# C rows of a state-space scan: spread over the partitions by transfers from device memory in place of matmuls and copies

## The chip, the cores and the metric

One Trainium2 chip, all 8 of its cores, one program. Each core computes 128 of the 8 x 128 output rows (two sequences of 512 positions, four tiles of 128 each); the cores don't exchange data. The metric is device time in microseconds of the slowest core. Each core has five engines with an instruction stream of their own: TensorE (PE, matmuls into PSUM), VectorE (DVE), ScalarE (ACT), GpSimd (POOL) and SyncE (SP, which here issues all DMA transfers). An engine runs its stream in order; between engines only semaphores set an order, and all of them are written out by hand.

## The reference

Six blocks with residuals: a Mamba-like mixer, a cross attention with SiLU weights, a mixture of experts, a linear attention, a softmax cross attention, and a second choice of experts. The change lies in the first, the mixer:

```
ssm_in = x_conv @ W_xproj.T
dt_raw, B_ssm, C_ssm = ssm_in[..., :1], ssm_in[..., 1:17], ssm_in[..., 17:]     # 16 states
delta = softplus(dt_raw @ W_dt.T + b_dt)
deltaA = exp(delta[..., None] * A)
deltaB_u = delta[..., None] * B_ssm[:, :, None, :] * x_conv[..., None]
def step(h, inp):
    dA, dBu, c = inp
    h = dA * h + dBu
    y = einsum('bds,bs->bd', h, c)          # sum over the states of h times C
    return h, y
```

## The kernel before

Channels lie on the 128 partitions (256 channels in two halves, `DH`), positions along the free dimension, in `NB` = 2 blocks of 256 positions (`S`). The 16 states are taken two at a time: p = 0..15 numbers the pairs, p // 8 is the block, and 2 * (p % 8) + k the state.

Ahead of the loop over p, `steps(b)` on PE leaves the B and C rows of block b in rows 0 to 31 of a PSUM bank (B in 0 to 15, C in 16 to 31), three times over. `high_part`, `less_high`, `middle_parts` and `low_parts` (L615 to L629, L1041) split them into three bf16 parts in `parts`, so that one bf16 matmul with a one-column selector can copy a row exactly to all 128 partitions: `spread` (L1374), which puts the two rows of a pair into a PSUM bank with two matmuls.

For a pair p the engines do this:

- PE: `rows_b(p)` spreads B, `rows_c(p)` spreads C into the one bank `C_BANK`. `gather(p)` (L1415) adds the weighted states up in PSUM with identity matmuls of `hc` (four matmul records of 128x512 f32 to a pair).
- ACT: `decay(p, 0)`, `decay(p, 1)` (L1114) write exp(delta A) into PSUM; `rows_c(p)` (L1125) copies the C rows from PSUM to one of two buffers `cbc` in SBUF, as POOL reads no PSUM.
- DVE: `enter(p)` (L688) multiplies the B rows by delta u into `dbu`; `scan(p, k)` (L699) runs the recurrence into `hst`, two instructions for each state.
- POOL: `weigh(p)` (L472) multiplies `hst` by `cbc` into one of two buffers `hc`. It waits for the scans of the pair, for the C rows, and for `gather(p - 2)`, which frees its buffer.

The order on each stream matters here. PE in iteration p (L1487) runs: a `soft_unit` where p is 4, 5, 6, 8 or 11 to 15 (work for the softmax attention, put here to fill PE); `rows_b(p + 2)`; `rows_c(p + 1)`; some single steps; and `gather(p - 1)` last. So `rows_b(p + 3)`, one iteration on, stands behind `gather(p)`. DVE in iteration p (L729) runs `enter(p + 1)`, then the two scans of pair p. ACT (L1154) runs both decays, then `rows_c(p)`, then single steps. POOL has its first `weigh` behind a wait for both blocks' `du` (L470).

SP (L366) issues the loads of x and all weights in one go, then waits for `xk_low` (POOL, L438) and issues 32 small transfers that lay the split keys out in slots (`kz` and `kz_last`, L382 to L387), then 16 of the queries (`q_slots`, L388 to L392) as these come, and the output. `scores` (L1515), the first step after the loop on PE, waits for all of the slots of block 0.

Of the kernel before, what the change touches and what calls it, by code (L numbers as in the profile page):

```python
# [16 lines left out]
F32 = mybir.dt.float32  # L17
# [9 lines left out]
P = 128  # L27
SEQ = 512
TILES = SEQ // P
NB = 2  # L30
S = SEQ // NB
# [49 lines left out]
BC_BANK = (3, 7)  # L81
GATE_BANK = 4
B_BANK = (0, 6)
C_BANK = 1
DA_BANK = (2, 3)
Y_BANK = (4, 5)
MIX_BANK = 4
# [67 lines left out]
def build(nc, x_d, valid_d, mask_d, maskr_d, pack_d, out_d):  # L155

    with ExitStack() as ctx:
# [45 lines left out]
                                              ("absu", "expu", "lnu", "relu_u", "delta", "du"))  # L203
        dbu = sb("dbu", [P, 2, 2, DH, S])
        hst = sb("hst", [P, NS, DH, S])
        cbc = sb("cbc", [P, 2, 2, S])
        hc = sb("hc", [P, 2, 2, DH, S])
        yg = sb("yg", [P, DH, S])
        rest = yg
# [1 line left out]
        def room(buffer, at, *shape):  # L211
# [65 lines left out]
            zeroed parts_zeroed kz_zeroed rest_ready part_middle sq_term consts mv_ready var_ready rstd_ready shift_ready xn_ready xt_psum xt_ready res  # L277
            wconv_ready rows_psum taps_added aexp acol_ready conv_psum z_psum xc_ready xcm_ready zs_ready
            ssm_psum dt_psum part_hi parts_ready relu_ready exp_ready soft_ready small_ready lr_ready du_ready delta_ready
            b_psum c_psum da_ready c_ready dbu_ready h_ready hc_ready first_hc_ready last_hc_ready y_added  # L280
            yg_ready mix_out keep_ready
            xm_ready0 xm_ready1
            xk_full xk_high xk_rest xk_middle xk_low xk_slots xq_full xq_high xq_rest xq_middle xq_low xq_slots0 xq_slots1
# [52 lines left out]
        def normalise(n, eng, ops):  # L336
# [9 lines left out]
            ops.tensor_tensor(prob[:, at:at + k, 0:P], prob[:, at:at + k, 0:P], over.to_broadcast([P, k, P]),  # L346
                              ALU.mult).then_inc(s["weights_ready%d" % (n >= POOL_WEIGHTS)], 1)

        def weighed(eng, n):

            if n in SHARED_UNITS:
                eng.wait_ge(s["share_weighed"], SHARED_UNITS.index(n) + 1)
            else:
                eng.wait_ge(s["weighed"], 4 * (VECTOR_UNITS.index(n) + 1))
# [11 lines left out]
        @block.sync  # L366
        def _(sp):

            xv = x_d.rearrange("(t p) d -> p t d", p=P)
            for b in range(NB):  # L370
                sp.dma_start(x_res[:, b * TT:(b + 1) * TT, :], xv[:, b * TT:(b + 1) * TT, :]).then_inc(s["ld_x%d" % b], 16)
            for pk in ("first", "inner", "mixer", "xatt", "soft", "moe0", "linatt", "moe1"):
                sp.dma_start(w[pk]["all"][:, :], pack_d[pk]).then_inc(s["ld_" + pk], 16)
                if pk == "mixer":
                    sp.dma_start(valid[:, :], valid_d).then_inc(s["ld_valid"], 16)
                    sp.dma_start(mask_i[:, 0, :, :], mask_d).then_inc(s["ld_mask"], 16)
                    sp.dma_start(mask_i[:, 1, :, :], maskr_d).then_inc(s["ld_mask"], 16)


            sp.wait_ge(s["xk_low"], 1)  # L380
            sp.wait_ge(s["kz_zeroed"], 2)
            for slot, (_, k) in enumerate(SLOTS):  # L382
                for j in range(2):
                    at = SLOT * slot + HD * j
                    rows = slice(DK * j, DK * (j + 1))
                    sp.dma_start(kz[at:at + HD, j], kparts[rows, k, 0:P]).then_inc(s["xk_slots"], 16)
                    sp.dma_start(kz_last[at:at + HD, :, j, :], kparts[rows, k, P:KPAD]).then_inc(s["xk_slots"], 16)  # L387
            for b in range(NB):  # L388
                for slot, (q, _) in enumerate(SLOTS):
                    sp.wait_ge(s[("xq_high", "xq_middle", "xq_low")[q]], b + 1)  # L390
                    sp.dma_start(q_slots[SLOT * slot:SLOT * (slot + 1), b],
                                 qparts[:, b, q, :]).then_inc(s["xq_slots%d" % b], 16)  # L392

            sp.wait_ge(s["res"], at_res(5, 1))
            sp.dma_start(out_d, x_res[:, OWN, :]).then_inc(s["stored"], 16)
            sp.wait_ge(s["stored"], 16)

        @block.gpsimd
        def _(pool):
# [72 lines left out]
            def weigh(p):  # L472

                pool.wait_ge(s["h_ready"], 2 * p + 2)
                pool.wait_ge(s["c_ready"], p + 1)
                if p >= 2:
                    pool.wait_ge(s["y_added"], p - 1)
                i = p % PAIRS
                if p + 2 == NB * PAIRS:

                    for k in range(2):
                        nc.gpsimd.tensor_tensor(hc[:, p % 2, k], hst[:, 2 * i + k],
                                                cbc[:, p % 2, k:k + 1, :].to_broadcast([P, DH, S]),
                                                ALU.mult).then_inc(s["first_hc_ready" if k == 0 else "hc_ready"], 1)
                    return
                nc.gpsimd.tensor_tensor(hc[:, p % 2], hst[:, 2 * i:2 * i + 2],  # L486
                                        cbc[:, p % 2].rearrange("p k (o t) -> p k o t", o=1)
                                        .to_broadcast([P, 2, DH, S]), ALU.mult).then_inc(s["hc_ready"], 1)


# [50 lines left out]
        def _(dve):  # L541
# [72 lines left out]

            def less_high(b):  # L615
                dve.wait_ge(s["part_hi"], b + 1)
                v.tensor_tensor(rest[0:96, b, :], ps[0:96, BC_BANK[b], 0:S], parts[0:96, b, :],
                                ALU.subtract).then_inc(s["rest_ready"], 1)

# [136 lines left out]


            dve.wait_ge(s["h_ready"], 2 * NB * PAIRS)
            dve.wait_ge(s["c_ready"], NB * PAIRS)
            dve.wait_ge(s["y_added"], NB * PAIRS - 2)  # L760
            for k in range(2):
                v.tensor_tensor(hc[:, 1, k], hst[:, NS - 2 + k], cbc[:, 1, k:k + 1, :].to_broadcast([P, DH, S]),
                                ALU.mult).then_inc(s["last_hc_ready"], 1)
            gated(1)

# [247 lines left out]
        def _(act):  # L1013
# [27 lines left out]
            def high_part(b):  # L1041
                act.wait_ge(s["ssm_psum"], b + 1)
                a.copy(parts[0:96, b, :], ps[0:96, BC_BANK[b], 0:S]).then_inc(s["part_hi"], 1)

            def step_abs(b):
                act.wait_ge(s["dt_psum"], b + 1)
                for dh in range(DH):
                    ins = a.activation(absu[:, b, dh, :], ps[:, DT_BANK[b], 0:S], ACT.Abs, bias=m["bdt"][:, dh:dh + 1],
                                       scale=m["wdt"][:, dh:dh + 1])
                ins.then_inc(s["act_step"], 1)  # L1050
# [32 lines left out]
            step_square(0)  # L1083
            step_relu(0)
            step_log(0)
            act.wait_ge(s["consts"], 1)
            a.activation(acol[:, :, :], acol[:, :, :], ACT.Exp).then_inc(s["aexp"], 1)
            high_part(1)
            step_abs(1)
            step_exp(1)  # L1090
            step_square(1)
            act.wait_ge(s["ld_xatt"], 16)
            act.wait_ge(s["xk_psum"], 1)
            for to, signal in ((kparts[:, 0, :], "xk_high"), (k_rest[:, :], "xk_full")):
# [27 lines left out]
                                       scale=acol[:, dh, n:n + 1])  # L1122
                ins.then_inc(s["da_ready"], 1)

            def rows_c(p):  # L1125
                act.wait_ge(s["c_psum"], p + 1)
                if p >= 2:
                    act.wait_ge(s["hc_ready"], p - 1)
                a.copy(cbc[:, p % 2].rearrange("p k t -> p (k t)"), ps[:, C_BANK, :]).then_inc(s["c_ready"], 1)  # L1129

            def soft_unit(u):

                act.wait_ge(s["su_psum"], u + 1)
# [20 lines left out]
            for p in range(NB * PAIRS):  # L1154
                if p % PAIRS == 0:
                    act.wait_ge(s["delta_ready"], p // PAIRS + 1)
                decay(p, 0)
                decay(p, 1)
                rows_c(p)
                if p == 0:  # L1160
                    step_relu(1)
                    step_log(1)
                    middle_keys()
                if p in SOFT_AT:
                    soft_unit(SOFT_AT.index(p))
                if p == PAIRS + 2:
                    variances()
                if p == PAIRS + 3:
                    shifted()
                if p == PAIRS + 4:  # L1170
                    xt_copy(1, 0)
                if p == PAIRS + 5:
                    act.wait_ge(s["xq_psum"], 1)
                    for to, signal in ((qparts[:, 0, 0, :], "xq_high"), (q_rest[:, 0], "xq_full")):
                        a.activation(to, ps[:, SILU_Q_BANK[0], 0:S], ACT.Identity, bias=xa["bq"]).then_inc(s[signal], 1)
                if p == PAIRS + 6:
                    act.wait_ge(s["xq_rest"], 1)
                    a.copy(qparts[:, 0, 1, :], q_rest[:, 0]).then_inc(s["xq_middle"], 1)
# [135 lines left out]
        def _(pe):  # L1314
# [69 lines left out]
                    pe.wait_ge(s["dbu_ready"], p - 1)  # L1384
                spread(B_BANK[p % 2], p, 0, "b_psum")

            def rows_c(p):
                if p >= 1:
                    pe.wait_ge(s["c_ready"], p)
                spread(C_BANK, p, NS, "c_psum")  # L1390

            rows(0)
            gates(0)
            rows(1)
# [7 lines left out]
            pe.wait_ge(s["consts"], 1)  # L1402
            pe.wait_ge(s["parts_ready"], 1)
            rows_b(0)
            rows_c(0)
            rows_b(1)

            def silu_value_rows():
# [78 lines left out]
            for p in range(NB * PAIRS):  # L1487
# [4 lines left out]
                    pe.wait_ge(s["parts_ready"], NB)  # L1492
                if p + 2 < NB * PAIRS:
                    rows_b(p + 2)
                if p + 1 < NB * PAIRS:
                    rows_c(p + 1)
                if p == 0:
                    skipped(0)
                if p == 2:
# [15 lines left out]
            def scores(b, g):  # L1515

                if g == 0:
                    pe.wait_ge(s["xk_slots"], 16 * 4 * len(SLOTS))
                    pe.wait_ge(s["xq_slots%d" % b], 16 * len(SLOTS))
                    if b == 0:  # L1520

                        pe.wait_ge(s["dbu_ready"], NB * PAIRS)
                        pe.wait_ge(s["c_ready"], NB * PAIRS)
                        pe.wait_ge(s["h_ready"], 2 * NB * PAIRS)
                for i in range(3):
                    u = (b * G + g) * 3 + i
# [425 lines left out]
```

## Time and profile before

| | |
|---|---|
| time, median of 3 runs | 210.23 us (210.03 to 210.61) |
| the profiled execution's own time | 210.81 us |
| its span, first to last instruction, slowest core (core 2) | 208.8 us |
| spans of the 8 cores | 203.0 to 208.8 us |
| granted TensorE clock, mean of core 2 | 0.894 |
| busy share of the span: PE, DVE, ACT, POOL | 80%, 69%, 48%, 36% |
| instructions: PE, DVE, ACT, POOL | 898, 327, 251, 71 |
| DMA: mean rate over the span | 42 GB/s |

The busy shares are means over stages with different limits, so they don't tell what bounds the loop over p, which runs from about 25 to 99 us. The clock is a share of TensorE's full speed: 1.00 is 2.4 GHz, 0.50 is 1.2 GHz. Row numbers below (L486 and so on) are lines of the kernel before.

### The profile page before, as it was taken

The numbers are of one execution on the slowest core, as the hardware profiler recorded it, in microseconds if no ns is written. First come the engines' busy times: TensorE is split into PE (matmuls) and PEld (weight loads), VectorE is DVE, ScalarE is ACT, GpSimd is POOL, SyncE is SP. The second block draws the span as 40 slices with busy tenths as digits, with TensorE's granted clock in tenths as the row PEclk, the third lists the DMA queues.
The fourth block names the chain that finished last, engine by engine and source line by source line (L and its number), as shares of the span: only waits on it lengthen the run. The fifth ranks groups of instructions, "written<-read, shape, count | busy, mean of one in ns | idle before, by whom it ended". The sixth has DMA issues, their size and how long they took to land.

```text
span 208.8 us, 2756 instructions; the slowest of 8 cores (203.0 to 208.8 us)
## 1 busy us (share of the span) xinstructions
PE 167.4 (80%) x898; PEld 102.8 (49%) x898; DVE 143.7 (69%) x327; ACT 100.3 (48%) x251; POOL 74.8 (36%) x71
## 2 busy tenths in 40 slices
PE   7598161299978777999949898799599999995993
PEld 2486030145435353644424763265356797754951
DVE  6463999949999999986884449888940014359335
ACT  2139975335967629795721178017514431047200
POOL 2146012664574867474352008612520000117010
PEclk9799855569999996999976999999958999999799
DMA  6799910010000000012001300000000000000000
GB/s 76 234 332 332 342 65 16 16 20 16 0 0 0 0 0 0 3 47 57 0 0 27 77 0 2 3 0 2 0 0 3 0 0 3 0 0 0 3 0 13
DMA packets 6893, 8.81 MB, mean 42 GB/s; under 512 B 2912, under 2 KB 5728, under 8 KB 6624
## 3 DMA queue, kind: packets, MB, share of 16 engines
q1 hardware_dynamic: 6880, 8.65, 14.2%
q8 instruction: 7, 0.11, 0.2%
q14 instruction: 6, 0.05, 0.1%
HBM read 7.20 MB, written 0.07 MB: 35 GB/s over the span
## 4 chain that ended last, share of the span: by engine, by line
PE 42%; DVE 23%; issue 14%; ACT 12%; POOL 4%; DMA 3%; SPq 1%; POOLq 0%; DVEq 0%; ACTq 0%
PE ps L1316 40%; DVE hst L708 9%; ACT ps L1121 4%; DMA w_inner<-pack_inner 3%; ACT att L1296 3%; DVE xn L567 1%; PE ps L1324 1%; ACT att L1219 1%; DVE relu_u L837 1%; DVE dbu L694 1%; POOL hc L486 1%; DVE hc L931 1%; POOL rstd L408 1%; DVE oT L865 1%; ACT cbc L1129 1%
## 5 line engine op out<-in xcount | busy, mean ns | idle before, releaser
L486 POOL TENSOR_TENSOR hc<-hst,cbc 128x1024 f32<-128x1024 f32 x14 | 33.0, 2358 | 22.2 <-DVE hst L708 14.2
L1316 PE MATMUL ps<-hc,w_first 128*128 128x512 f32 x64 | 33.6, 655 | 8.5 <-POOL hc L486 8.5
L1121 ACT ACTIVATE ps<-delta,acol 128x256 f32<-128x256 f32 x64 | 27.3, 469 | 10.3 <-DVE hst L708 10.1
L408 POOL TENSOR_TENSOR rstd<-veps,mhalf 128x2 f32<-128x2 f32 x10 | 7.4, 736 | 61.3 <-DVE veps L562 59.5
L1316 PE MATMUL ps<-parts,pickb 96*128 96x256 bf16 x64 | 12.5, 304 | 13.7 <-ACT cbc L1129 6.8
L694 DVE TENSOR_TENSOR dbu<-du,ps 128x1024 f32<-128x1024 f32 x16 | 19.5, 1217 | 4.1 <-PE ps L1316 3.3
L1316 PEld LDWEIGHTS ps<-hc,w_first 128*128 128x128 f32 x64 | 12.2, 207 | 20.2 <-POOL hc L486 10.2
L708 DVE TENSOR_TENSOR_SCAN hst<-ps,hst,dbu 128x256 f32<-128x256 f32 x32 | 21.4, 730 | 0.5 <-issue 0.5
L708 DVE TENSOR_TENSOR_SCAN hst<-ps,dbu 128x256 f32<-128x256 f32 x32 | 19.5, 670 | 0.0
L1316 PEld LDWEIGHTS ps<-parts,pickb 96*128 96x128 bf16 x64 | 5.5, 103 | 21.7 <-ACT cbc L1129 9.5
L363 POOL TENSOR_TENSOR att<-att,keep 128x512 f32<-128x512 f32 x6 | 8.1, 1347 | 13.1 <-ACT att L1219 13.0
L1129 ACT COPY cbc<-ps 128x512 f32<-128x512 f32 x16 | 9.3, 580 | 6.1 <-POOL hc L486 3.6
L1316 PE MATMUL ps<-w_moe,xnT 128*128 128x512 f32 (+1 forms) x28 | 11.4, 519 | 0.0
L363 DVE TENSOR_TENSOR att<-att,keep 128x512 f32<-128x512 f32 (+1 forms) x12 | 9.8, 844 | 1.4 <-ACT att L1219 1.2
L1219 ACT ACTIVATE att<-ps 128x512 f32<-128x512 f32 (+1 forms) x18 | 8.2, 525 | 4.4 <-PE ps L1316 4.3
L567 DVE TENSOR_SCALAR xn<-x_res,mv,rstd 128x128 f32<-128x128 f32 x16 | 7.2, 485 | 4.1 <-POOL rstd L408 4.1
L1316 PE MATMUL ps<-parts 128*128 128x512 bf16 x28 | 8.7, 448 | 1.2 <-DVE parts L575 1.2
L1324 PE MATMUL ps<-w_first,xn 128*128 128x128 f32 x18 | 4.2, 309 | 6.4 <-DVE xn L567 6.4
L1316 PE MATMUL ps<-k,w_soft 64*128 64x154 f32 x64 | 9.3, 300 | 0.0
L1316 PEld LDWEIGHTS ps<-k,w_soft 64*128 64x128 f32 x64 | 8.1, 186 | 0.7 <-issue 0.5
L1316 PE MATMUL ps<-w_linatt,absu 128*128 128x512 f32 x12 | 8.4, 859 | 0.0
L1019 ACT COPY xnT<-ps 128x256 f32<-128x256 f32 x8 | 3.0, 371 | 10.7 <-PE ps L1324 10.7
(215 smaller groups left out, 338.1 us busy)
## 6 DMA issues: line engine op xcount, KB each, us to landing
w_soft<-pack_soft SPq DMA_DIRECT2D x1, 2060.0 KB, 16.8
w_xatt<-pack_xatt SPq DMA_DIRECT2D x1, 1041.0 KB, 11.3
q_slots<-qparts SPq DMA_DIRECT2D x16, 64.0 KB, 2.6
w_linatt<-pack_linatt SPq DMA_DIRECT2D x1, 897.0 KB, 19.2
w_moe<-pack_moe SPq DMA_DIRECT2D x1, 588.0 KB, 18.0
w_moe<-pack_moe SPq DMA_DIRECT2D x1, 580.0 KB, 19.6
w_mixer<-pack_mixer SPq DMA_DIRECT2D x1, 520.0 KB, 8.4
w_inner<-pack_inner SPq DMA_DIRECT2D x1, 512.0 KB, 6.1
```

The costliest lines, as they stand in the source:

```text
L363: ops.tensor_tensor(part, part, keep[:, i // 2, b:b + 1, :].to_broadcast([P, heads, S]), ALU.mult).then_inc(s["xm_ready%d" % (i == 1)], 1)
L408: nc.gpsimd.tensor_tensor(rstd[:, b, :], veps[:, b, :], mhalf[:, :], ALU.pow).then_inc(s["rstd_ready"], 1)
L486: nc.gpsimd.tensor_tensor(hc[:, p % 2], hst[:, 2 * i:2 * i + 2], cbc[:, p % 2].rearrange("p k (o t) -> p k o t", o=1) .to_broadcast([P, 2, ...
L567: ins = v.tensor_scalar(xn[:, b, t, :], x_res[:, b * TT + t, :], mv[:, b, t, 0:1], rstd[:, b, t:t + 1], ALU.subtract, ALU.mult)
L694: v.tensor_tensor(dbu[:, p % 2], du[:, b].rearrange("p (o a) t -> p o a t", o=1) .to_broadcast([P, 2, DH, S]), ps[:, B_BANK[p % 2], :].rea ...
L708: ins = v.tensor_tensor_scan(hst[:, n, dh, :], ps[:, DA_BANK[k], half_cols(dh)], dbu[:, p % 2, k, dh, :], first, ALU.mult, ALU.add)
L1121: ins = a.activation(ps[:, DA_BANK[k], half_cols(dh)], delta[:, b, dh, :], ACT.Exp, scale=acol[:, dh, n:n + 1])
L1129: a.copy(cbc[:, p % 2].rearrange("p k t -> p (k t)"), ps[:, C_BANK, :]).then_inc(s["c_ready"], 1)
L1219: a.activation(weights[(b * G + g) % 3][:, 2 * i:2 * i + n, :].rearrange("p j t -> p (j t)"), ps[:, SCORE_BANK[i], 0:n * S], ACT.Silu, sca ...
L1296: ins = a.activation(prob[:, at, :], ps[:, bank, k * KEYS:(k + 1) * KEYS], ACT.Exp, bias=nmx[:, 1, at:at + 1], scale=DK ** -0.5, accum_out ...
L1316: return nc.tensor.matmul(out, lhsT, rhs, start=start, stop=stop, **kw)
L1324: ins = nc.tensor.transpose(ps[:, NORM_BANK[layer, b], tile_cols(i)], xn[:, b, t, :], ident)
```

## The change

The C rows no longer go through `spread`, `C_BANK` and the ACT copy. Instead, once for each block, ACT copies the 32 rows from PSUM as they are to `c_rows` in SBUF, SP stores the 16 C rows (16 KB) to the new tensor `c_dram` in device memory, and for each pair SP issues a transfer that reads the pair's two rows (2 KB) once for each partition into `cbc`, which has three buffers now (256 KB written for each pair). POOL's wait for the copy becomes a wait for the transfer, on one semaphore for each buffer. Removed are `rows_c` on PE (16 calls of two matmuls) and on ACT (16 copies), and the waits on `c_ready` in `scores`. `less_high(1)` on DVE gets a wait for ACT's second row copy, and ACT's first row copy a wait for `less_high(0)`.

On SP the new issues stand around the 32 key slots: ahead of them the store of block 0, the spreads of pairs 0 to 2 and the store of block 1; behind them the spreads of pairs 3 to 15, and then the queries.

```diff
-        cbc = sb("cbc", [P, 2, 2, S])
+        cbc = sb("cbc", [P, C_BUFS, 2, S])
+        c_rows = sb("c_rows", [32, NB, S])
+        c_dram = nc.dram_tensor("c_dram", (NB, NS, S), F32).ap()
...
+        def c_landed(eng, p):
+
+            eng.wait_ge(s["c_ready%d" % (p % C_BUFS)], 16 * (p // C_BUFS + 1))
...
+            def store_rows(b):
+
+                sp.wait_ge(s["rows_copied"], b + 1)
+                sp.dma_start(c_dram[b], c_rows[NS:2 * NS, b, :]).then_inc(s["rows_stored"], 16)
+
+            def spread_c(p):
+
+                b, i = divmod(p, PAIRS)
+                if i == 0:
+                    sp.wait_ge(s["rows_stored"], 16 * (b + 1))
+                if p >= C_BUFS:
+                    sp.wait_ge(s["hc_ready"], p - C_BUFS + 1)
+                sp.dma_start(cbc[:, p % C_BUFS].rearrange("p k t -> p (k t)"),
+                             c_dram[b, 2 * i:2 * i + 2].rearrange("(o k) t -> o (k t)", o=1)
+                             .to_broadcast([P, 2 * S])).then_inc(s["c_ready%d" % (p % C_BUFS)], 16)
+
+            store_rows(0)
+            for p in range(C_BUFS):
+                spread_c(p)
+            store_rows(1)
             sp.wait_ge(s["xk_low"], 1)
             sp.wait_ge(s["kz_zeroed"], 2)
             for slot, (_, k) in enumerate(SLOTS):
...
+            for p in range(C_BUFS, NB * PAIRS):
+                spread_c(p)
             for b in range(NB):
                 for slot, (q, _) in enumerate(SLOTS):
...
                 pool.wait_ge(s["h_ready"], 2 * p + 2)
-                pool.wait_ge(s["c_ready"], p + 1)
+                c_landed(pool, p)
...
                 dve.wait_ge(s["part_hi"], b + 1)
+                if b:
+                    dve.wait_ge(s["rows_copied"], b + 1)
...
+            def rows_copied(b):
+
+                act.wait_ge(s["ssm_psum"], b + 1)
+                if b == 0:
+                    act.wait_ge(s["rest_ready"], 1)
+                a.copy(c_rows[:, b, :], ps[0:32, BC_BANK[b], 0:S]).then_inc(s["rows_copied"], 1)
...
             step_log(0)
+            rows_copied(0)
             act.wait_ge(s["consts"], 1)
...
             step_square(1)
+            rows_copied(1)
...
-            def rows_c(p):
-                act.wait_ge(s["c_psum"], p + 1)
-                if p >= 2:
-                    act.wait_ge(s["hc_ready"], p - 1)
-                a.copy(cbc[:, p % 2].rearrange("p k t -> p (k t)"), ps[:, C_BANK, :]).then_inc(s["c_ready"], 1)
...
-                rows_c(p)
...
-            def rows_c(p):
-                if p >= 1:
-                    pe.wait_ge(s["c_ready"], p)
-                spread(C_BANK, p, NS, "c_psum")
...
-            rows_c(0)
...
-                if p + 1 < NB * PAIRS:
-                    rows_c(p + 1)
...
-                        pe.wait_ge(s["c_ready"], NB * PAIRS)
```

## Rows read from the trace of the kernel before

**Rows 1.** Busy time by stretch: us; PE, PEld, DVE, ACT, POOL; PEclk, DMA, GB/s.
```profile
56.00:89.00 33.00, 27.10 (x110) 15.01 (x109) 32.20 (x48) 22.77 (x57) 21.09 (x12) 0.95 0.00 0
```

**Rows 2.** Timeline, DVE: start us, us, operation, [idle before, releaser].
```profile
44.85 1.22 DVE L694 TENSOR_TENSOR dbu<-du,ps 128x1024 f32<-128x1024 f32 x1 [3.25 <-PE ps L1316]
...
56.84 1.22 DVE L694 TENSOR_TENSOR dbu<-du,ps 128x1024 f32<-128x1024 f32 x1
...
57.98 2.43 DVE L708 TENSOR_TENSOR_SCAN hst<-ps,dbu 128x256 f32<-128x256 f32 x4
...
60.54 1.22 DVE L694 TENSOR_TENSOR dbu<-du,ps 128x1024 f32<-128x1024 f32 x1
```

**Rows 3.** The page's costliest groups: count, busy us, mean ns, idle before.
```profile
L1316 PE MATMUL ps<-parts,pickb 96*128 96x256 bf16 x64 | 12.5, 304 | 13.7 <-ACT cbc L1129 6.8
...
L1129 ACT COPY cbc<-ps 128x512 f32<-128x512 f32 x16 | 9.3, 580 | 6.1 <-POOL hc L486 3.6
```

**Rows 4.** Chain that ended last, in order of time: start us, us, engine, line.
```profile
79.23 0.53 ACT cbc L1129
```

**Rows 5.** Timeline, SP: issues of transfers; of 32 key slots the first and last.
```profile
3.68 0.88 SPq L376 DMA_DIRECT2D mask_i<-mask  x1
4.61 0.43 SPq L377 DMA_DIRECT2D mask_i<-mask_tail  x1
...
8.81 0.74 SPq L373 DMA_DIRECT2D w_moe<-pack_moe  x1
30.09 0.79 SPq L386 DMA_DIRECT2D kz<-kparts  x1
...
50.41 0.61 SPq L387 DMA_DIRECT2D kz_last<-kparts  x1
```

**Rows 6.** Timeline, POOL: the first two weighings, and the fourth.
```profile
38.21 4.66 POOL L486 TENSOR_TENSOR hc<-hst,cbc 128x1024 f32<-128x1024 f32 x2 [4.24 <-DVE du L658]
...
49.02 2.36 POOL L486 TENSOR_TENSOR hc<-hst,cbc 128x1024 f32<-128x1024 f32 x1 [2.09 <-PE ps L1316]
```

**Rows 7.** DMA issues: count, KB each, median us from issue to landing.
```profile
q_slots<-qparts SPq DMA_DIRECT2D x16, 64.0 KB, 2.6
...
w_moe<-pack_moe SPq DMA_DIRECT2D x1, 580.0 KB, 19.6
...
out<-x_res SPq DMA_DIRECT2D x1, 64.0 KB, 1.6
```

**Rows 8.** Busy time by stretch, near the end of the loads.
```profile
25.00:26.00 1.00, 0.00 (x0) 0.00 (x0) 0.97 (x2) 1.00 (x4) 0.49 (x1) 0.50 0.88 365
```

**Rows 9.** Timeline, PE: gatherings after long, no and short idle time; a soft unit.
```profile
40.61 3.78 PE L1316 MATMUL ps<-hc,w_first 128*128 128x512 f32 x4 [6.49 <-POOL hc L486]
...
49.12 1.88 PE L1316 MATMUL ps<-hc,w_first 128*128 128x512 f32 x4
50.84 0.95 PE L1316 MATMUL ps<-w_xatt,w_soft 128*128 128x154 f32 x6
51.62 0.60 PE L1316 MATMUL ps<-parts,pickb 96*128 96x256 bf16 x4
...
79.80 0.61 PE L1316 MATMUL ps<-parts,pickb 96*128 96x256 bf16 x2 [2.36 <-ACT cbc L1129]
80.20 3.27 PE L1316 MATMUL ps<-hc,w_first 128*128 128x512 f32 x4
```

**Rows 10.** Timeline, ACT and DVE ahead of the loop.
```profile
22.09 0.36 ACT L1043 CAST parts<-ps 96x256 bf16<-96x256 f32 x1
22.25 0.17 DVE L683 TENSOR_SCALAR acol<-acol 128x32 f32<-128x32 f32 x1
...
26.36 0.41 DVE L617 TENSOR_TENSOR yg<-ps,parts 96x256 f32<-96x256 f32 x1
```

**Rows 11.** Timeline at the loop's end: query slots on SP, the first scores.
```profile
89.00 8.36 SPq L391 DMA_DIRECT2D q_slots<-qparts  x8
...
99.23 0.60 PE L1316 MATMUL ps<-q_slots,kz 128*128 128x256 bf16 x4 [0.17 <-issue]
```

More of the change, by code:

```diff
@@ L83 @@
 B_BANK = (0, 6)
-C_BANK = 1
+C_BUFS = 3
 DA_BANK = (2, 3)
@@ L279, in build @@
             ssm_psum dt_psum part_hi parts_ready relu_ready exp_ready soft_ready small_ready lr_ready du_ready delta_ready
-            b_psum c_psum da_ready c_ready dbu_ready h_ready hc_ready first_hc_ready last_hc_ready y_added
+            b_psum rows_copied rows_stored da_ready c_ready0 c_ready1 c_ready2 dbu_ready h_ready hc_ready first_hc_ready last_hc_ready y_added
             yg_ready mix_out keep_ready
@@ L482, in weigh @@
                         nc.gpsimd.tensor_tensor(hc[:, p % 2, k], hst[:, 2 * i + k],
-                                                cbc[:, p % 2, k:k + 1, :].to_broadcast([P, DH, S]),
+                                                cbc[:, p % C_BUFS, k:k + 1, :].to_broadcast([P, DH, S]),
                                                 ALU.mult).then_inc(s["first_hc_ready" if k == 0 else "hc_ready"], 1)
@@ L486, in weigh @@
                 nc.gpsimd.tensor_tensor(hc[:, p % 2], hst[:, 2 * i:2 * i + 2],
-                                        cbc[:, p % 2].rearrange("p k (o t) -> p k o t", o=1)
+                                        cbc[:, p % C_BUFS].rearrange("p k (o t) -> p k o t", o=1)
                                         .to_broadcast([P, 2, DH, S]), ALU.mult).then_inc(s["hc_ready"], 1)
@@ L758, in _ @@
             dve.wait_ge(s["h_ready"], 2 * NB * PAIRS)
-            dve.wait_ge(s["c_ready"], NB * PAIRS)
+            last = (NB * PAIRS - 1) % C_BUFS
+            c_landed(dve, NB * PAIRS - 1)
             dve.wait_ge(s["y_added"], NB * PAIRS - 2)
             for k in range(2):
-                v.tensor_tensor(hc[:, 1, k], hst[:, NS - 2 + k], cbc[:, 1, k:k + 1, :].to_broadcast([P, DH, S]),
+                v.tensor_tensor(hc[:, 1, k], hst[:, NS - 2 + k], cbc[:, last, k:k + 1, :].to_broadcast([P, DH, S]),
                                 ALU.mult).then_inc(s["last_hc_ready"], 1)
```

## The prediction

> **What bounds the kernel now.** I read the busy shares first and then set them aside, because they average over stages; the change touches only the loop over p. For that stretch I took the table of busy time by stretch [rows 1]: from 56 to 89 us DVE is busy 32.20 of 33.00 us, PE 27.10, ACT 22.77, POOL 21.09. DVE is the bound. Its timeline says the same: one `enter` of 1.22 and four scan instructions of 2.43 make 3.65 us, and the next `enter` starts 3.70 us after the last [rows 2]. There is one hole, at 44.85: DVE waited 3.25 us for PE's B rows [rows 2].
>
> Then I looked at what the change takes out: 32 of the 64 selector matmuls, 304 ns each, and 16 copies of 580 ns on ACT [rows 3]. The chain of waits names the ACT copy in the loop's second block [rows 4], which would make the C path look like the bound. But a chain follows one of several paths that end almost together, and DVE has 0.80 us of idle time in 33. So in steady state I credit no more than that.
>
> Last I read the stream that the change loads, SP [rows 5]. It issues the 32 key slots one after another from 30.09 to 51.02 us (50.41 + 0.61), that is 20.93 us, 0.65 us each. Before, that was free: nothing waits for these slots until the scores at 99.23 [rows 11].
>
> **The change part by part.**
>
> *Removed.* 32 x 0.304 = 9.7 us of PE and 16 x 0.58 = 9.3 us of ACT [rows 3]. Both lie beside DVE's 3.65 us for each pair, so I cost this at nothing; the cover is DVE, and were it gone the gain would be a rival below. The hole at 44.85 stays: it comes from `gather(0)`, which starts when POOL has weighed pair 0 (38.21 + 2.36) and keeps PE for 3.78 us in front of the B rows of pair 4 [rows 6, 9]. No C row is part of that.
>
> *Added ahead of the loop.* Two ACT copies of 32 rows. The nearest row is the 96x256 cast, 0.36 us [rows 10], of which about 0.27 shows before the next start. The first stands in front of the exponential of `acol`, whose result DVE takes at 22.25 with no idle time behind [rows 10]; DVE comes 0 to 0.36 us later, I take 0.27. The second delays the decays of pair 0, which end before DVE wants them. The new wait in `less_high(1)` is for that copy, over by about 25.5 us (by my shifts), and DVE took that step only at 26.36 [rows 10]; queued behind it are the first scans, and nothing is late.
>
> *Added on SP, and this decides.* Stream order is store 0, spreads 0 to 2, store 1, the 32 key slots, then spread 3. So the C rows of pair 3 leave only after all key slots have been issued.
>
> 1. Store 0 can be issued at about 22.5 us, but the loads still run: 365 GB/s at 25 us [rows 8], and the last of them lands at 8.81 + 19.6 = 28.4 [rows 5, 7]. A store to device memory took 1.6 us from issue to landing [rows 7]. If it overtakes the loads it lands at 24.1, if it moves wholly behind them at 30.0. I take 29.2, as one queue carries all of them.
> 2. Three spreads and store 1 are issued. The mask loads have the spreads' shape, 2 KB for each partition; they took 0.88 and 0.43 us to issue [rows 5]. With 0.65 each, four issues are 2.6 us, and the key slots start at 31.8 instead of 30.09 (bounds: 30.1, where all is over before the keys are ready, to 33.4).
> 3. 32 key slots: +20.93, so 52.7 (51.0 to 54.3).
> 4. Spread 3, issue to landing: 64 KB took 2.6 us [rows 7]; 192 KB more at 365 GB/s [rows 8] are 0.5. I take 3.1 (2.6, as if size were free, to 4.1, at half that rate with a slow issue). The C rows of pair 3 are there at 55.8 (53.6 to 58.4).
>
> POOL's `weigh(3)` started at 49.02 before [rows 6]; now it starts at 55.8. Pairs 0 to 2 are not late: their rows land by about 34, and POOL starts at 38.21 [rows 6].
>
> *Who waits for POOL.* `gather(3)` waits for `weigh(3)`; PE's next soft unit and the B rows of pair 7 are queued behind `gather(3)`; DVE's `enter(7)` waits for these. DVE can run on alone through the scans of pair 5 and then stands still. The sum from the landing on: `weigh` 2.36 [rows 6]; `gather(3)` 3.78, because PE will have been idle from 52.2, after the B rows of pair 6 [rows 9], to 58.2, and after 6.49 us of idle time it took 3.78 at 1.2 GHz, after 2.36 us 3.27, after none 1.88 at 2.4 GHz [rows 9]; soft unit 0.95 [rows 9]; B rows and the start of `enter` 0.46 (as at 40.61 + 3.78 to 44.85 [rows 2, 9]). That is 7.55 us, so `enter(7)` starts at 63.35. It was 56.84 [rows 2]: **6.5 us late**. Bounds: 53.6 with a gathering at 2.4 GHz (5.65) gives 59.25, 2.4 late; 58.4 with the soft unit also at half clock (8.5) gives 66.9, 10.1 late.
>
> *Afterwards.* Spread p + 3 waits for `weigh(p)` and takes about 3.1 us; POOL wants it three pairs on, 3 x 3.70 - 2.36 = 8.7 us after [rows 2, 6]. So from spread 6 on the transfers are hidden, and DVE runs at its old pace with 6.5 us lost; it has no idle time with which to make them good [rows 1]. The query slots, now behind spread 15, wait for POOL's `weigh(12)`, which ends before the queries come, so they keep their place. The scores wait for query slots (issued until 97.36) as much as for the last gathering [rows 11], so PE's freed time brings nothing there either. The rest of the kernel depends on the loop and moves as a whole.
>
> Sum: the profiled execution's own time is 210.81 (span 208.8), with the 6.5 it would be 217.3. The median of the runs is 0.58 lower, 210.23, so I forecast **216.7 us**, 212.6 to 220.3 by the bounds.
>
> **The rivals.**
>
> *Hidden anyway (210.5).* For this the rows of pair 3 would have to be there by 49 us: the 32 issues in front would take 14 us, 0.45 each, as the long loads' did, and not 0.65. Then only the 0.27 us ahead of the loop are left. The rows speak against it: first and last issue of the 32 are 20 us apart in the trace [rows 5]. The Trainium skill, DMA: Bandwidth & Descriptors, section "Issuing engines are not separate DMA queues", says that the time a sequencer needs to initiate a DMA is usually small relative to the DMA itself. By that rule the place in SP's stream would not matter and the time would be 210.5; this trace, with 0.65 us of issue for transfers of 4 and 16 KB, doesn't bear it out. Chance 0.06.
>
> *Faster (206.5).* The chain is right, and the C copy holds up the loop in one place: PE waits 2.36 us for it until 79.80 and then gathers for 3.27 us [rows 4, 9]. Without it that gathering could start at most 2.36 us earlier and take 1.88: 2.36 + 1.39 = 3.75 us. It decides only if the rows of pair 3 come by 49 us, as above, and if DVE waits for that gathering; DVE's 0.80 us of idle time say it doesn't. Chance 0.04.
>
> *Transfers slower than three buffers bear (about 230).* If a spread takes longer than 8.7 us, each three pairs take that excess more. At 12 us, 3.3 / 3 = 1.1 us a pair, 12 pairs: 13 us on top. Against it: 2.6 us for query slots [rows 7], and device memory is idle in the loop [rows 1]. Chance 0.03.
>
> *PE falls to half clock in the loop (up to 227).* Nine pairs' C matmuls are 9 x 0.61 = 5.5 us of PE's 27.10 in 33 [rows 1, 3]. The 21.6 left, doubled, are 43.2: 10 us over, at most, on top of 6.5. For it: after 2.36 us of idle time the clock did fall [rows 9]. Against: with 5.9 us of idle time in 33, in pieces, the granted clock is 0.95 [rows 1], and a slow PE is a busy one. Chance 0.07.
>
> **How the numbers follow.** Forecast 0.80, rivals 0.06, 0.04, 0.03, 0.07. The forecast's bounds already hold 8 in 10, so the range is 212.6 to 220.3. A difference under 0.3% (0.6 us) can't be told from none here. Faster is the second rival, 0.04; within 0.3% the first, 0.06; slower all else, 0.90.
>
> **What the profile will show.** Right: SP's timeline has the first key slot near 32 and spread 3 near 53 us; the fourth weighing starts near 56 after a long wait for a transfer; DVE idles some 6 us in front of one `enter` near 63, and its other pairs keep 3.7 to 3.9 us. Wrong: the fourth weighing at 49; or waits for transfers at later pairs; or a granted clock well under 0.95 in the loop. The steps that I trust least are the landing of store 0 behind the loads and the length of one spread, together some 2 us either way.

## The result, and the profile after

The changed kernel takes 221.02 us (median; 219.02 to 221.88), the kernel before beside it 210.42 (210.03 to 212.94). The ratio is 1.0459, with a 95% interval of 1.0406 to 1.0512: 9.7 us slower, 220.1 beside 210.42. The forecast was 216.7, the range 212.6 to 220.3. The direction came out as predicted; the increase is half as large again as the 6.5 us that were forecast, at the upper end of the range, and the median of the four executions lies 0.7 us above it. The profiled execution took 220.2 us (span 218.0, slowest core 4), that of before 210.81 (span 208.8, slowest core 2): 9.4 us, on which the points below are counted.

In some executions part of the cores (in the profiles of e1 to e4, e9 and e10 cores 2, 3, 6 and 7) were granted about 0.81 of the clock where the others had 0.90, with the kernel before too; such times are read only beside the kernel before on the same chip, or by the cores at the higher clock.

The page of the changed kernel, its span, busy shares, costliest groups of the C path, shares of the chain, and transfers (count, KB, median us to landing):

```profile
span 218.0 us, 2682 instructions; the slowest of 8 cores (211.9 to 218.0 us)
...
PE 165.6 (76%) x863; PEld 100.8 (46%) x866; DVE 144.1 (66%) x327; ACT 92.6 (42%) x237; POOL 74.8 (34%) x71
...
PE 38%; DVE 14%; ACT 12%; SPq 11%; issue 10%; DMA 9%; POOL 5%; POOLq 0%; DVEq 0%; ACTq 0%
...
L1349 PE MATMUL ps<-parts,pickb 96*128 96x256 bf16 x32 | 6.7, 298 | 8.3 <-DVE dbu L724 7.0
...
cbc<-c_dram SPq DMA_DIRECT2D x16, 256.0 KB, 4.3
```

The change does what it says: 32 selector matmuls are left of 64 [rows 3], the ACT copies are gone, 16 transfers are there. PE, DVE, ACT and POOL are all a smaller share of a longer span. What is new is in the chain of work that ended last: 11% of it is SP's queue and 9% DMA, where they had 1% and 3% before.

SP's timeline from 20 us on (start us, us, engine, line; lines with x3 or x13 run several issues together) shows why:

```profile
20.42 0.34 SPq L389 DMA_DIRECT2D c_dram<-c_rows  x1
28.97 1.28 SPq L398 DMA_DIRECT2D cbc<-c_dram  x3
30.29 0.43 SPq L389 DMA_DIRECT2D c_dram<-c_rows  x1
30.84 0.78 SPq L412 DMA_DIRECT2D kz<-kparts  x1
...
51.23 0.62 SPq L413 DMA_DIRECT2D kz_last<-kparts  x1
51.89 44.93 SPq L398 DMA_DIRECT2D cbc<-c_dram  x13
```

Store 0 is issued at 20.42, and its landing, 8.5 us later, releases the spreads of pairs 0 to 2 at 28.97. The first of 32 key slots goes out at 30.84, the last at 51.23, and only then, at 51.89, spread 3. The waits of POOL and DVE for them (us in total, times, longest):

```profile
DVE dbu L724 <- PE ps L1349: 13.6, 2, 10.3
...
POOL hc L514 <- DMA cbc<-c_dram: 12.3, 1, 12.3
```

One wait for a transfer in the whole run, of 12.3 us, and DVE's hole of 10.3 behind it. The same two in the timeline of all engines:

```profile
42.79 2.35 POOL L514 TENSOR_TENSOR hc<-hst,cbc 128x1024 f32<-128x1024 f32 x1 [1.70 <-PE ps L1349]
43.08 1.22 DVE L724 TENSOR_TENSOR dbu<-du,ps 128x1024 f32<-128x1024 f32 x1 [3.26 <-PE ps L1349]
...
57.41 4.64 POOL L514 TENSOR_TENSOR hc<-hst,cbc 128x1024 f32<-128x1024 f32 x2 [12.27 <-DMA cbc<-c_dram]
59.80 3.78 PE L1349 MATMUL ps<-hc,w_first 128*128 128x512 f32 x4 [9.66 <-POOL hc L514]
63.38 1.67 PE L1349 MATMUL ps<-w_xatt,w_soft 128*128 128x154 f32 x6
64.89 0.38 PE L1349 MATMUL ps<-parts,pickb 96*128 96x256 bf16 x2
65.31 1.22 DVE L724 TENSOR_TENSOR dbu<-du,ps 128x1024 f32<-128x1024 f32 x1 [10.35 <-PE ps L1349]
66.90 2.43 DVE L738 TENSOR_TENSOR_SCAN hst<-ps,dbu 128x256 f32<-128x256 f32 x4 [0.37 <-ACT ps L1161]
69.47 1.22 DVE L724 TENSOR_TENSOR dbu<-du,ps 128x1024 f32<-128x1024 f32 x1
...
98.41 1.22 DVE L724 TENSOR_TENSOR dbu<-du,ps 128x1024 f32<-128x1024 f32 x1 [0.46 <-DVE hst L738]
...
108.52 0.60 PE L1349 MATMUL ps<-q_slots,kz 128*128 128x256 bf16 x4 [0.51 <-issue]
```

`weigh(3)` starts at 57.41 (49.02 before [rows 6]), `gather(3)` behind it runs at half clock for 3.78 us after 9.66 us without work, and `enter(7)` starts at 65.31 (56.84 before [rows 2]), 8.47 late. The first scores start at 108.52 (99.23 [rows 11]), 9.29 late. So nine tenths of the loss arise in this one place.

The hole of 10.35 is larger than these 8.47 because core 4 enters the loop earlier than core 2 of the kernel before did: `enter(0)` starts at 23.45 and 25.22. Counted from each core's own `enter(0)`, `enter(7)` comes 4.6 to 10.2 us later than before on the eight cores, 7.0 in the mean.

The stretch behind the hole, as the busy time by stretch has it (us; PE, PEld, DVE, ACT, POOL; clock, DMA share, GB/s):

```profile
56.00:66.00 10.00, 6.20 (x15) 3.56 (x16) 0.69 (x1) 0.91 (x4) 6.88 (x3) 0.56 0.46 107
66.00:98.00 32.00, 25.61 (x95) 13.79 (x93) 30.88 (x46) 19.77 (x52) 18.82 (x12) 0.95 0.25 58
```

From 66 to 98 us DVE is busy 30.88 of 32 and the clock is 0.95, as in [rows 1]: the loop has its old bound and pace again, with PE and ACT less busy and no faster for it.

### The profile page after: what moved, and what is told of

It reads as the page before. It is cut to its first block, busy times and chain, and to the rows that moved or that the text cites. A ratio compares the mean times of both kernels' runs of the same rounds, so it can differ in the third digit from the quotient of the medians.

```text
span 218.0 us, 2682 instructions; the slowest of 8 cores (211.9 to 218.0 us)
## 1 busy us (share of the span) xinstructions
PE 165.6 (76%) x863; PEld 100.8 (46%) x866; DVE 144.1 (66%) x327; ACT 92.6 (42%) x237; POOL 74.8 (34%) x71
## 4 chain that ended last, share of the span: by engine, by line
PE 38%; DVE 14%; ACT 12%; SPq 11%; issue 10%; DMA 9%; POOL 5%; POOLq 0%; DVEq 0%; ACTq 0%
PE ps L1349 36%; SPq L413 5%; SPq L412 4%; DVE hst L738 4%; DMA c_dram<-c_rows 4%; POOL hc L514 3%; ACT ps L1161 3%; DMA cbc<-c_dram 3%; ACT att L1329 2%; DMA w_inner<-pack_inner 2%; DVE xn L595 1%; ACT att L1252 1%; PE ps L1357 1%; DVE relu_u L868 1%; DVE hc L962 1%
## 5 line engine op out<-in xcount | busy, mean ns | idle before, releaser
L1349 PE MATMUL ps<-hc,w_first 128*128 128x512 f32 x64 | 36.2, 696 | 26.0 <-POOL hc L514 25.9
L1349 PE MATMUL ps<-parts,pickb 96*128 96x256 bf16 x32 | 6.7, 298 | 8.3 <-DVE dbu L724 7.0
L1349 PEld LDWEIGHTS ps<-parts,pickb 96*128 96x128 bf16 x32 | 3.0, 104 | 13.4 <-DVE dbu L724 8.0
L1172 ACT ACTIVATE k<-ps,w_soft 128x154 f32<-128x154 f32 x8 | 2.6, 387 | 15.0 <-PE ps L1349 15.0
L1349 PEld LDWEIGHTS ps<-w_xatt,w_soft 128*128 128x128 f32 x32 | 5.9, 222 | 3.8 <-issue 3.5
```

The lines of the kernel that those rows point to most:

```text
L1349: return nc.tensor.matmul(out, lhsT, rhs, start=start, stop=stop, **kw)
```

## The experiments

Theory: key slots ahead of spread 3 on SP delay the C rows of pair 3, and all else follows. Rivals: the transfers themselves are too slow, or PE's clock falls; and, within the theory, what made spread 3 land later than I had put it. Edits are against the changed kernel, unless said otherwise.

### The order on SP: e1, e7, and e2

Twelve key slots go ahead of spread 3, and four behind each of spreads 3 to 7; all transfers and their order among themselves stay as they are (`key_slots(a, b)` issues the slots a to b - 1).

```diff
+            key_slots(0, 12)
             for p in range(C_BUFS, NB * PAIRS):
                 spread_c(p)
+                if p >= C_BUFS:
+                    key_slots(12 + 4 * (p - C_BUFS), 16 + 4 * (p - C_BUFS))
```

> The changed kernel with nothing but SP's order altered: 12 key slots ahead of spread 3, and four behind each of spreads 3 to 7. Theory (the 32 key slots in front of spread 3 cost all of it): the fourth weighing starts near 49 us with no wait for a transfer, the hole on DVE ahead of the B rows of pair 7 is gone, and the time is 210.5 us, within 1 us of the kernel before. Rival A (the transfers from device memory are themselves too slow for the loop): waits for transfers remain at several pairs and the time stays at 216 or more. Rival B (the C path on TensorE and ScalarE was a bound): 207 or less.

Measured: 214.48 us (213.78 to 216.94), on a chip where the kernel before took 217.22 (215.83 to 222.23), one of those with four cores at 0.81. No transfer is waited for, `weigh(3)` starts between 46.9 and 51.7 on all cores, and there is no hole in front of `enter(7)`. The order is the cause of the hole. The time is 1.3% under that of the kernel before here, but the four slower cores set both times, and no profile of the kernel before was taken on this chip, so what makes this difference isn't shown. I repeated it where all cores were near 0.9, with both kernels beside it.

> The kernel before, unaltered, as a measure of every core on the same chip as the next three. Expected of every theory: 1.000 against itself; on cores at full clock 32.3 us from the B rows' use of pair 7 to that of pair 15, as in its first profile. On a core whose matmuls are granted less than the full clock, the theory that the C path isn't a bound expects the same 32.3; the rival (there TensorE is a bound, and the change frees it) more than 32.7.

> The changed kernel, unaltered, on the same chip as the kernel before. Theory: the ratio of the first comparison, 1.046; on a chip where some cores' matmuls are granted less clock, 1.02 to 1.046, as there the removed matmuls count for something.

> The changed kernel with the key slots spread out among the transfers, as in the first experiment, now beside the kernel before's own cores. Theory: within 0.5% of the kernel before where all cores are at full clock. Rival (the freed TensorE and ScalarE time is worth something): 0.985 to 0.99, as the first comparison had it (214.5 to 217.2).

Measured there: the kernel before (e5) 210.95 against 211.09 (ratio 0.9985, 0.9957 to 1.0012), with 32.3 us from `enter(7)` to `enter(15)` on each of its eight cores, all at 0.90 or more, so that a core at 0.81 remains untried; the changed kernel (e6) 220.51, ratio 1.0440 (1.0409 to 1.0471), the same result on another chip; the other order (e7) 213.06, ratio 1.0091 (1.0057 to 1.0126). POOL and DVE in the other order, on its slowest core, 7:

```profile
45.87 2.35 POOL L524 TENSOR_TENSOR hc<-hst,cbc 128x1024 f32<-128x1024 f32 x1 [1.70 <-PE ps L1359]
46.16 1.22 DVE L734 TENSOR_TENSOR dbu<-du,ps 128x1024 f32<-128x1024 f32 x1 [3.25 <-PE ps L1359]
...
50.48 2.36 POOL L524 TENSOR_TENSOR hc<-hst,cbc 128x1024 f32<-128x1024 f32 x1 [2.25 <-PE ps L1359]
50.82 1.21 DVE L734 TENSOR_TENSOR dbu<-du,ps 128x1024 f32<-128x1024 f32 x1
```

`weigh(3)` at 50.48 is released by PE, not by a transfer, and stands beside `enter(5)` as before. So the order on SP is worth 220.51 - 213.06 = 7.5 of the 9.4 us on this chip.

The remaining 1.9 us over the kernel before I had not expected (half a per cent at most). Between ACT's last instruction on `xc_both` ahead of the loop and the scores I find 0.5 to 0.85 of it: 0.13 ahead of `enter(0)`, 0.36 at the last pair (4.27 us between its two `enter`, 3.91 before), and on five cores some 0.3 more, as the first scan of pair 14 waits 0.2 for a decay. The last pair is late because an idle time of 0.46 on DVE stands in front of `enter(15)`, where the kernel before has it in front of the scans of pair 15. On the other three cores DVE's last scan ends no later for it (10.9 us behind the start of `enter(14)` in both kernels). But on POOL `weigh(14)` is later, and behind it the last step for the queries; and on every core, before and after, the scores start 0.09 us behind the landing of the eighth query slot. What the 0.46 us are isn't shown.

Where the rest lies isn't shown either. Behind the scores the cores of the kernel before differ among themselves by some 4 us (105.2 to 109.6 us from the scores to the end; 108.1 to 109.7 in e7), and that goes with PE's clock: in the first profile core 5, with 105.3 us, has 1.00 from 147 to 157 us, and core 2, with 109.5, has 0.66 from 148 to 158. Whether the change has a part in that wasn't tried.

In e2 24 key slots go ahead of spread 3 and the last 8 behind spread 5.

```diff
+            key_slots(0, 24)
             for p in range(C_BUFS, NB * PAIRS):
                 spread_c(p)
+                if p == C_BUFS + 2:
+                    key_slots(24, 32)
```

> The changed kernel with 24 of the 32 key slots ahead of spread 3 and 8 behind spread 5. Theory: eight issues of 0.65 us fewer bring the fourth weighing, and the whole time behind it, 5.2 us forward: about 215 us (214 to 216). Rival (it is the number of transfers or the rate of device memory, not the queue on SP): no change, 219 to 221.

Measured: 216.52 us (215.84 to 216.97), where the kernel before took 217.22 and e1 214.48. The theory in its linear form, each key slot taken from the front gives back its 0.65 us, fails: on cores 0, 1, 4 and 5 eight slots, 5.2 us of issue, took away the whole hole, 7 us in the mean of the changed kernel's cores. The weighing itself came forward much as put, from 31.2 to 25.6 us behind `enter(0)` in the mean; the time behind it did not follow one for one. DVE, POOL and PE on core 3 of e2:

```profile
49.69 1.22 DVE L734 TENSOR_TENSOR dbu<-du,ps 128x1024 f32<-128x1024 f32 x1
...
51.42 4.67 POOL L524 TENSOR_TENSOR hc<-hst,cbc 128x1024 f32<-128x1024 f32 x2 [4.45 <-DMA cbc<-c_dram]
...
53.83 2.39 PE L1359 MATMUL ps<-hc,w_first 128*128 128x512 f32 x4 [0.86 <-POOL hc L524]
...
57.47 1.22 DVE L734 TENSOR_TENSOR dbu<-du,ps 128x1024 f32<-128x1024 f32 x1 [0.47 <-PE ps L1359]
```

`weigh(3)` is 1.73 us behind `enter(5)` (0.49 ahead of it before), it waited 4.45 us for its transfer, and DVE lost 0.47. From `weigh(3)` to `enter(7)` are 6.05 us here, as PE had been idle for 0.86 only. On core 0, at full clock, it was 0.67 behind and nothing was lost; on core 7 it was 3.35 behind, PE had been idle for 2.68, and the hole was 3.28. DVE reaches `enter(7)` 7.33 us after `enter(5)` (56.84 - 49.51 before), so `weigh(3)` may start 7.33 - 6.05 = 1.3 us behind `enter(5)` at 0.81 of the clock, and by the same sum 1.9 at full clock, where the way takes 5.42 (e4, below); there no core of e2 came that near. The loss is a threshold with two slopes: nothing at first, then each microsecond in full, and soon PE's lower clock on top.

### The half clock behind the hole: e4

PE gets 28 matmuls whose result nobody reads, just ahead of `gather(3)`, so that it is not idle while the transfer is awaited.

```diff
+                if p == 4:
+                    pe.wait_ge(s["parts_ready"], NB)
+                    keep_warm(28, 1)
                 if p >= 1:
                     gather(p - 1)
```

> The changed kernel with 28 matmuls without use (bank 1, which C no longer needs) in front of the gathering of pair 3, so that TensorE is not idle while it waits for the C rows. Theory (of the 7.9 us between the fourth weighing's start and the B rows' use, 1.9 in the gathering and 0.7 in the soft unit are the half clock): the gathering takes 1.9 to 2.2 us and the soft unit 0.95, the time falls by 2 to 2.6, to about 218. Rival (the clock doesn't matter, POOL's second weighing in a row does): no change, 220.

Measured: 220.46 us (220.03 to 220.9), on the chip of e1 and e2. On the four cores at full clock `weigh(3)` to `enter(7)` takes 5.42 or 5.43 us; in the changed kernel it takes 7.90 on core 4, 6.8 to 8.2 on the others and 7.4 in the mean. Core 0:

```profile
56.85 6.96 POOL L514 TENSOR_TENSOR hc<-hst,cbc 128x1024 f32<-128x1024 f32 x3 [10.56 <-DMA cbc<-c_dram]
59.25 1.98 PE L1349 MATMUL ps<-hc,w_first 128*128 128x512 f32 x4 [2.73 <-POOL hc L514]
61.07 0.95 PE L1349 MATMUL ps<-w_xatt,w_soft 128*128 128x154 f32 x6
62.27 1.22 DVE L724 TENSOR_TENSOR dbu<-du,ps 128x1024 f32<-128x1024 f32 x1 [6.27 <-PE ps L1349]
```

The gathering takes 1.98 instead of 3.78 and the soft unit 0.95 instead of 1.67. That is 2.5 us of core 4's loss, 2.0 in the mean, due to PE's clock after the idle time; the matmuls end 2.73 us ahead of the gathering here, and the clock held over these. The total doesn't show it, as the four cores at 0.81 are the slowest here, and on them the same way takes 7.1 to 8.9.

### Why spread 3 lands so late: e3, e8, e9

From issue to landing spread 3 took 5.4 us on core 4, 3.4 to 5.6 over the eight cores and 4.5 in the mean, and later spreads of the same 256 KB mostly 3.0 to 3.8. I had put 3.1. Spreads 3 to 5 issued together, and two later ones, each alone, on core 4 of the changed kernel (min/median/max):

```profile
L398 SPq DMA_DIRECT2D cbc<-c_dram x3: 430/430/442, 51.9 to 52.8; - x3
...
DMA to landing us min/median/max: 5.4/5.6/5.7
...
L398 SPq DMA_DIRECT2D cbc<-c_dram x2: 319/319/319, 66.2 to 71.8; - x2
...
DMA to landing us min/median/max: 3.1/3.5/3.8
```

Three suspects: the two spreads issued right behind it, the key slots still under way, and the 128 readings of one and the same 2 KB. First, SP waits for the landing of spread 3 before it issues spread 4:

```diff
+                if p == C_BUFS + 1:
+                    c_landed(sp, C_BUFS)
```

> The changed kernel with one more wait on SP: spread 4 is issued only when spread 3 has landed. Theory (spread 3 lands after 5.5 us and not 3.1 because spreads 4 and 5 are issued right behind it and share the DMA engines): it lands after 3.0 to 3.6 us, the fourth weighing comes some 2 us earlier, 218 us. Rival (the first transfer after a pause is slow by itself, or the core's neighbours cause it): 5 us as before and no change in time, 220.

Measured: 220.83 us (219.77 to 221.32), and spread 3, now alone, lands after 4.5, 3.4, 5.2, 4.6, 3.3, 4.0, 3.3 and 3.6 us on cores 0 to 7. Alone it is still slow on some cores, so its two followers are not the whole cause; the mean, 4.0 instead of 4.5, is within what the cores differ by. Then SP waits until all key slots have landed:

```diff
+            sp.wait_ge(s["xk_slots"], 16 * 4 * len(SLOTS))
             for p in range(C_BUFS, NB * PAIRS):
                 spread_c(p)
```

> The changed kernel with a wait on SP for the landing of all key slots ahead of spread 3. If spread 3 lands late (3.4 to 5.7 us) because the key slots' small writes still hold the DMA engines, the wait ends 1 to 2 us after the last slot's issue and spread 3 then lands in 3.0 to 3.4 us, with the fourth weighing where it was. Rival (the burst or the neighbours slow it): the wait takes time and spread 3 still lands after 3.4 to 5.7 us, so that the fourth weighing is later by the wait.

Measured: 220.79 us (one run); SP waits 1.2 us for the slots, and spread 3 lands 4.2, 3.2, 3.4, 3.7, 3.1, 3.4, 3.9 and 5.0 us after its issue. On core 7:

```profile
L398 SPq DMA_DIRECT2D cbc<-c_dram x3: 320/425/427, 53.8 to 54.6; - x3
...
DMA to landing us min/median/max: 5.0/5.3/5.5
```

With all key slots landed it can still take 5 us, so they are not the whole cause. But the mean falls to 3.7, from 4.5 in e6 on the same chip, so a part may be theirs. Last, each partition reads 2 KB of its own from a packed weight in device memory. The C rows aren't delivered, so `hc` and what follows from it are computed with other numbers; the amount of work is the same.

```diff
-                             c_dram[b, 2 * i:2 * i + 2].rearrange("(o k) t -> o (k t)", o=1)
-                             .to_broadcast([P, 2 * S])).then_inc(...)
+                             pack_d["soft"][:, 2 * S * i % 4096:2 * S * i % 4096 + 2 * S]).then_inc(...)
```

> The changed kernel, with every spread reading 128 different rows of 2 KB from a weight tensor in device memory in place of the same 2 KB 128 times; the C rows themselves are not delivered, so this part of the computation is left out, and only the times of the transfers count. Theory (it is the one 2 KB place read 128 times by all cores' transfers that makes spread 3 land after 3.4 to 5.7 us): it lands after 2.6 to 3.2 us on all cores, the fourth weighing is 1 to 2 us earlier. Rival (reading one place is no slower; it is the cores' transfers at the same moment): 3.4 to 5.7 us as before.

Measured: 219.67 us (one run; the kernel before beside it 216.2, 210.56 to 217.48). Spread 3 lands after 3.4, 3.0, 2.9, 3.6, 4.2, 2.9, 3.1 and 3.2 us, 3.3 in the mean, and the median of the transfers from 66 us on is 2.6 to 2.9 on every core, 3.1 to 3.7 in the changed kernel. `weigh(3)` comes 1.3 us earlier behind `enter(0)` in the mean. Core 5 of e9, spreads 3 to 5, which took 5.2/5.3/5.5 in the changed kernel:

```profile
L398 SPq DMA_DIRECT2D cbc<-pack_soft x3: 427/427/553, 51.4 to 52.4; - x3
...
DMA to landing us min/median/max: 2.9/3.1/3.9
```

So in the later transfers reading one 2 KB place 128 times costs about half a microsecond, on every core. For spread 3 the mean is 1.2 us lower than in the changed kernel, of the 1.4 by which it exceeded my 3.1. How much of that is due to the one place isn't told apart: the edit changes the place and the tensor at once, e9 is a single run on another chip, and with the one place read as before e8 already had 3.7. Why the readings of one place take 3.0 us at one moment and core and 5.6 at another stays open; the last spread of all is slow even with rows of its own (4.2 to 5.1 us).

The Trainium skill, DMA: Bandwidth & Descriptors, section "Latency and other measured facts", tells of copies that run at half the rate when the rows of the partitions lie at certain distances in device memory, and takes it, as an inference, that their streams then meet in the same channels. Whether readings of one place slow each other in that way is a guess; no run here varied the distance.

### Taking out the half clock at the loop's start: e10, e11

The hole of 3.25 us at the fifth `enter` [rows 2] is in both kernels, and its gathering runs at half clock [rows 9]. As in e4, matmuls without a reader go ahead of it, here ahead of `gather(0)`: in e10 on top of the other order (30 of them), in e11 on the kernel before (18).

```diff
+                if p == 1:
+                    pe.wait_ge(s["parts_ready"], NB)
+                    keep_warm(18, 7)
                 if p >= 1:
                     gather(p - 1)
```

> The changed kernel with the key slots spread out among the transfers, and 30 matmuls without use (bank 1) ahead of the gathering of pair 0, so that TensorE is at full clock for it. Theory (the hole of 3.25 us on DVE ahead of the B rows of pair 4, which both kernels have, is half made of the half clock: 3.78 against 1.88 us): the hole shrinks to 1.3 to 1.5 us and the time falls by 1.9 us against the same kernel without them, from 1.009 to about 1.000 of the kernel before. Rival (POOL, which frees the next gathering, is what sets the pace there): no change, 1.009.

> The kernel before with 18 matmuls without use (bank 7) ahead of the gathering of pair 0. Theory: the same 1.9 us, 0.991 of the kernel before, faster than both. Rival (POOL sets the pace): 1.000.

Measured: e10 213.87 us, ratio 1.0138 (1.0064 to 1.0212); e11 215.56 us, ratio 0.9972 (0.9947 to 0.9997), which rests on two of its eight executions. Core 6, the slowest, of e11:

```profile
35.87 4.81 PE L1316 MATMUL ps<-parts 128*128 128x512 bf16 x17 [0.22 <-issue]
...
42.14 1.98 PE L1316 MATMUL ps<-hc,w_first 128*128 128x512 f32 x4 [1.46 <-POOL hc L486]
...
44.38 1.22 DVE L694 TENSOR_TENSOR dbu<-du,ps 128x1024 f32<-128x1024 f32 x1 [1.25 <-PE ps L1316]
```

The gathering takes 1.98 rather than 3.78 and the hole is 1.25 rather than 3.25, on all cores. From `enter(0)` to the scores e11 needs 72.0 us, before 74.0. Of these 2.0 us only 0.3% (0.6 us) appear in the time. In the profile they aren't given back behind the scores: from there to the end the slowest core takes 109.4 us, 109.5 before. It enters the loop later, with `enter(0)` at 26.75 us where the first profile of the kernel before has 25.22; over all cores and profiles this start lies anywhere between 23.1 and 28.0. The kernel before was not profiled on this chip, so what became of the rest stays open. For e10 the local gain is the same (at full clock the `enter` in question comes 4.81 us after the last, instead of 6.81), but four cores had 0.81, and the comparison decides nothing. That e11 is faster than the kernel before is thus not settled; it contains nothing of the change.

## Why the prediction was right and where it failed

| step, as put | predicted us | measured us (core 4) | excess |
|---|---|---|---|
| store 0 lands behind the loads | 29.2 | 28.95 | -0.25 |
| key slots start, after three spreads and store 1 | 31.8 | 30.84 | -0.96 |
| length of 32 key slots | 20.93 | 21.05 | +0.1 |
| spread 3, issue to `weigh(3)` | 3.1 | 5.5 | **+2.4** |
| `weigh(3)` to `enter(7)` | 7.55 | 7.90 | +0.35 |
| `enter(7)` late by | 6.5 | 8.47 | +2.0 |
| added between `enter(7)` and the scores | 0 | 0.82 | +0.8 |
| scores late by | 6.5 | 9.29 | +2.8 |

**What bounds the loop.** Right. DVE has its 3.65 us for each pair in both kernels, and 9.7 us of matmuls and 9.3 us of copies taken off PE and ACT brought nothing where all cores were near 0.9: with the C rows in time (e7) the kernel is still 0.9% slower than before.

**The block on SP.** Right, and shown by e7: the issue order alone is 7.5 of 9.4 us on that chip. Store 0 did wait behind the loads: issued 4 to 9 us earlier, it landed 0.2 us behind the last of them on all eight cores. The issues of a spread are shorter than I put, mostly 0.32 to 0.44 us and not 0.65. On core 4 it is thus the loads that set the start of the key slots, 7.4 us behind `enter(0)`; on cores 1 to 3, which enter the loop later, it is 4.9 us, as before, and there the store costs nothing.

**The term that was mis-sized** is "Spread 3, issue to landing: 64 KB took 2.6 us [rows 7]; 192 KB more at 365 GB/s [rows 8] are 0.5. I take 3.1". It measured 5.4 us on the slowest core and 4.5 in the mean, above the upper bound of 4.1. The rows that I scaled from were transfers that read different places; in e9, where each partition reads a place of its own, it is 3.3 in the mean. Half a microsecond of the excess is shown to go with the one place; the rest of its cause stays open. This term, +2.4, is most of the miss, and with the earlier start of the slots, -0.96, `weigh(3)` came 1.6 us after my 55.8.

**Behind the landing.** The mechanism was right: PE at half clock after its idle time, 3.78 us for the gathering as put, and e4 takes 2.5 us of it out with matmuls ahead of the gathering. The soft unit took 1.67 and not 0.95, as my upper bound had it; the rest was a little shorter.

**"DVE runs at its old pace with 6.5 us lost."** Missed by 0.82 us. The next pair takes 4.16 instead of 3.70, as its first scan waits 0.37 for a decay that ACT runs behind the late soft unit. The last pair takes 4.27 instead of 3.91 with the new C path, in e7 as well, and reaches the scores by way of POOL and the query slots. That the scores wait for query slots as much as for the last gathering was right; they are what ends last.

**The rivals.** *Hidden anyway* fell: the issues took 0.65 us each, all 32. Its 0.45 for the loads' issues holds for half of them; the others took 0.7 to 1.1 (0.74 and 0.88 in [rows 5]). Its price was wrong too: 0.27 us ahead of the loop were in fact 0.13, but a C path whose transfers are in time costs 1.9 us with the order of e7, not 0.27. *Faster* fell with e7, for cores near 0.9. *Transfers slower than three buffers bear* fell: there is one wait for a transfer, at pair 3, and even the slowest landing over all cores, 6.8 us, is under the 8.7 that I worked out. *PE falls to half clock in the loop* fell: 0.95 from 66 to 98 us; the 0.56 from 56 to 66 belongs to the hole.

**The rule on issuing.** A spread is mostly issued in 0.32 to 0.44 us and lands after 3.0 to 6.8: by itself it agrees with the rule of the Trainium skill, DMA: Bandwidth & Descriptors, section "Issuing engines are not separate DMA queues", that initiating is usually small beside the transfer. For the 32 key slots of 4 and 16 KB in a row, at 0.60 to 0.62 us of issue, this trace says otherwise: in e8 all of them had landed at most 1.9 us after the last one's issue began, and the 7.5 us of e7 are what following the rule would have cost.

## What to carry to other kernels

Before a transfer that an engine will wait for is put on a queue's stream, add up the issue times of everything ahead of it there; a row of small transfers that were free while nobody waited becomes the path. From the landing, follow the path to the bound engine instruction by instruction: a delay costs nothing within the slack, then its full length, and then PE's half clock besides. Look, too, at what the queue still carries: the small store here landed only with the loads ahead of it. And don't scale a landing time from transfers with another pattern of reading: bytes were the same in e9, and the time was not.

## What I had not expected of the hardware

- The same transfer of 256 KB, 128 times the same 2 KB, took from 3.0 to 6.8 us from issue to landing, by core and by moment; with a row of its own for each partition mostly 2.5 to 3.0 in the loop.
- Issue on SP did not go by the bytes: mostly 0.32 to 0.44 us for a spread of 256 KB, 0.60 to 0.62 for key slots of 16 and 4 KB.
- A store of 16 KB, issued while the loads ran, landed 0.2 us behind the last of them on all eight cores, up to 8.5 us after its issue; the 64 KB of the output took 1.6 [rows 7].
- Taking 2.0 us out of the path to the scores on every core (e11) shortened the kernel by 0.6 us only, by two executions.
